# Splitting and transposing the normalized x of the feed-forward part in SBUF and on a DMA queue in place of TensorE and PSUM

**Profiler page.** One profiled execution on the slowest core, in us unless ns is written; L12 is line 12 of the kernel. 1 busy time (PEld: TensorE's weight loads), 2 busy tenths in 40 slices (PEclk: granted clock), 3 DMA queues, 4 the chain that ended last, 5 costly groups with the idle time before them and its releaser, 6 DMA issues.

```text
span 857.7 us, 15796 instructions
## 1 busy us (share of the span) xinstructions
PE 824.9 (96%) x5872; PEld 503.7 (59%) x5872; DVE 722.9 (84%) x1058; ACT 413.2 (48%) x675; POOL 407.1 (47%) x304
## 2 busy tenths in 40 slices
PE   5889999999999999989999999999999999999996
PEld 4578777777777788644444544544544445445443
DVE  7798999999999989868949959779689598697795
ACT  2366554443333344445545455365365454553750
POOL 2320007988888800024626537347256365372471
PEclk9899999999999999999999999999999999999998
DMA  8056440112111000000000000000000000000001
GB/s 285 2 196 232 171 161 26 50 52 70 49 49 49 0 0 1 2 1 1 1 0 13 37 1 13 38 0 24 25 0 37 12 12 37 0 24 24 1 37 62
DMA packets 16545, 38.53 MB, mean 45 GB/s; under 512 B 1664, under 2 KB 2176, under 8 KB 16512
## 3 DMA queue, kind: packets, MB, share of 16 engines
q1 hardware_dynamic: 16512, 38.09, 12.5%
HBM read 29.69 MB, written 8.39 MB: 44 GB/s over the span
## 4 chain that ended last, share of the span: by engine, by line
PE 55%; DVE 0%; DMA 0%; DVEq 0%; issue 0%; SPq 0%
PE R L1096 26%; PE Z L1085 26%; PE SB L1110 2%; PE SB L1077 1%; PE XB L1077 1%; PE XB L1118 0%; DMA out<-ob 0%; DVE ob L1237 0%; PE SB L1125 0%; PE XB L1126 0%; DVE t L1223 0%; DVEq L1010 0%; DVE gr L1227 0%; SPq L1016 0%; DVEq L1236 0%
## 5 line engine op out<-in xcount | busy, mean ns | idle before, releaser
L1096 PE MATMUL R<-wt,gw 128*128 128x512 f16 x1024 | 236.7, 379 | 0.0
L1051 POOL TENSOR_TENSOR s<-s,sq 128x512 f32<-128x512 f32 x112 | 161.1, 1439 | 128.1 <-ACT sq L1174 128.0
L1163 ACT ACTIVATE gf<-Z 128x512 f32<-128x512 f32 x128 | 75.7, 591 | 213.7 <-PE Z L1085 213.7
L1096 PEld LDWEIGHTS R<-wt,gw 128*128 128x128 f16 x1024 | 100.1, 98 | 113.2 <-issue 0.8
L1200 DVE SCALAR_TENSOR_TENSOR gw<-gf,wsc,gw 128x512 f16<-128x512 f32 x128 | 124.1, 970 | 46.6 <-ACT gw L1169 46.5
L1208 DVE TENSOR_TENSOR s<-s,gf 128x512 f32<-128x512 f32 x112 | 144.9, 1294 | 0.6
L1085 PE MATMUL Z<-g_xt,wt 128*128 128x512 f16 x512 | 117.9, 379 | 1.1 <-PEq L562 1.1
L1085 PE MATMUL Z<-g_xt_odd,wt 128*128 128x512 f16 x512 | 117.7, 379 | 0.0
L1169 ACT ACTIVATE gw<-gf,wsc 128x512 f16<-128x512 f32 x128 | 92.4, 722 | 4.4
L681 PE MATMUL psum<-wo,ot 128*128 128x512 f16 x384 | 88.2, 379 | 5.8 <-DVE ot L852 5.8
L196 PE MATMUL psum<-xt,wq 128*128 128x256 f16 x768 | 91.4, 273 | 0.6 <-DVE pr L952 0.6
(11 more groups left out here) (148 smaller groups left out, 1121.9 us busy)
## 6 DMA issues: line engine op xcount, KB each, us to landing
xs<-x SPq DMA_DIRECT2D x16, 512.0 KB, 5.5
wt<-w_ffn SPq DMA_DIRECT2D x8, 1024.0 KB, 5.2
wc<-w_ffn SPq DMA_DIRECT2D x16, 512.0 KB, 3.2
out<-ob SPq DMA_DIRECT2D x32, 256.0 KB, 2.0
wt<-wk_t SPq DMA_DIRECT2D x1, 1024.0 KB, 6.4
wt<-wq_t SPq DMA_DIRECT2D x1, 1024.0 KB, 8.5
wt<-wv_t SPq DMA_DIRECT2D x1, 1024.0 KB, 11.5
wt<-wo_t SPq DMA_DIRECT2D x1, 1024.0 KB, 13.5
```

Of the source, the lines that this page charges most:

```text
L1051: g_.tensor_tensor(s12[:, 1], s12[:, 1], sq[:, h % 4], ALU.add).then_inc(s2_done, 1)
L1096: last = mm(R[tt][:, :], gw[:, a, h, tt * P:(tt + 1) * P], wpr[:, h, :], start=(h == 0 and a == 0), stop=(h == HB - 1 and a == 1))
L1163: a_.activation(gf[:, h % GR], Z[h % NZ][:, :], ACT.Gelu, scale=1.0 / X_SCALE).then_inc(gelu_done, 1)
```

**Timings so far.**

| | us |
|---|---|
| time, median of 3 runs | 860.88 |
| the profiled execution's own time | 859.85 |
| its span in the trace | 857.7 |
| PE (TensorE) busy | 824.9 (96%) |
| DVE (VectorE) busy | 722.9 (84%) |
| ACT (ScalarE) busy | 413.2 (48%) |
| POOL (GpSimd) busy | 407.1 (47%) |
| `down` matmuls (L1096), 1024 | 236.7, no idle time before them |
| `up` matmuls (L1085), 1024 | 235.6, 1.1 idle before them |
| TensorE transposes of x in this stage (L1077), 112 | 16.8 |

**Reference program.**

```python
def layernorm(x, w, b, eps=LN_EPS):
    mu = jnp.mean(x, axis=-1, keepdims=True)
    var = jnp.mean((x - mu) ** 2, axis=-1, keepdims=True)
    return (x - mu) * jax.lax.rsqrt(var + eps) * w + b
h = jnp.einsum('btd,hd->bth', x, absmean(W_fc))      # d = 512, h = 2048, weights -1, 0, 1
h = jax.nn.gelu(h, approximate=False)
h = layernorm(h, ln_w, ln_b)
return jnp.einsum('bth,dh->btd', h, absmean(W_proj))
...
x = x + jnp.tanh(g_xattn[0]) * _L0_xattn_ref(_layernorm(x, axis=-1), ctx_1024, ...)
x = x + jnp.tanh(g_ffn[0]) * _L0_ffn_ref(_layernorm(x, axis=-1), ...)      # x is (2, 2048, 512)
```

**Patch.** TensorE no longer transposes x in this stage. ScalarE copies `g_xn` to a float16 high half in SBUF, VectorE subtracts that from `g_xn` for the low half, both in a buffer `xh` for two tiles, and SyncE's queue starts a DMA transpose for each half of each tile, into the same `g_xts` as before (groups 1 to 7; group 0 is prepared as before). ScalarE waits for the transposes of two tiles earlier before it refills `xh`, and VectorE's next `scale_group` waits for its own subtraction. The store loop of SyncE is unrolled and the transposes stand between the stores. `colsum` and `pick` move into `t1` to free SBUF.

```diff
+            xh = sb(ffn, "xh", [P, 2, 2, D], f16)
...
                 def _(sp):
-                    with sp.Fori(0, NG) as g:
+                    def turn(g, tt):
+                        n = GT * (g - 1) + tt + 1
+                        if tt == 0 and g > 1:
+                            sp.wait_ge(z_prod, HB * (g - 1))
+                        sp.wait_ge(xh_ready, n)
+                        sp.dma_start_transpose(g_xts[g % 2][:, 0, :, tt * P:(tt + 1) * P], xh[:, 0, tt % 2, :]).then_inc(x_turned[tt % 2], 16)
+                        sp.wait_ge(xl_ready, n)
+                        sp.dma_start_transpose(g_xts[g % 2][:, 1, :, tt * P:(tt + 1) * P], xh[:, 1, tt % 2, :]).then_inc(x_turned[tt % 2], 16)
...
+                    for g in range(NG + 1):
                         for tt in range(GT):
-                            sp.wait_ge(ob_ready, GT * g + tt + 1)
-                            sp.dma_start(out_v[:, ds(2 * g + tt // 2, 1), tt % 2, :],
-                                         ob[:, tt % 2:tt % 2 + 1, :]).then_inc(stored[tt % 2], 16)
+                            if g:
+                                store(g - 1, tt)
+                            if g + 1 < NG:
+                                turn(g + 1, tt)
...
-                        for k in range(DB):
-                            last = nc.tensor.transpose(XT_BANKS[tt][:, k * P:(k + 1) * P], g_xn[:, tt, k * P:(k + 1) * P], ident[:])
-                        last.then_inc(g_xt_prod, 1)
...
-                            if not final and n in (3, 5, 7, 9):
-                                transpose_x(g + 1, (n - 3) // 2, first)
...
-                        pe.wait_ge(g_xt_ready, GT * g + GT)
+                        if first:
+                            pe.wait_ge(g_xt_ready, GT)
+                        else:
+                            pe.wait_ge(x_turned[0], 16 * GT * g)
+                            pe.wait_ge(x_turned[1], 16 * GT * g)
...
-                    def x_high(g, par, tt):
-                        act.wait_ge(g_xt_prod, GT * g + tt + 1)
-                        a_.copy(g_xts[par][:, 0, :, tt * P:(tt + 1) * P],
-                                XT_BANKS[tt][:, :].rearrange("p (k n) -> p k n", k=DB)).then_inc(g_xt_hi, 1)
+                    def x_high(g, tt, first):
+                        act.wait_ge(g_xn_ready, GT * g + tt + 1)
+                        if not (first and tt < 2):
+                            act.wait_ge(x_turned[tt % 2], 16 * GT * (g - 1) + 32 * (tt // 2))
+                        a_.copy(xh[:, 0, tt % 2, :], g_xn[:, tt, :]).then_inc(xh_ready, 1)
...
-                    def x_low(g, par, tt):
-                        dve.wait_ge(g_xt_hi, GT * g + tt + 1)
-                        v.tensor_tensor(g_xts[par][:, 1, :, tt * P:(tt + 1) * P],
-                                        XT_BANKS[tt][:, :].rearrange("p (k n) -> p k n", k=DB),
-                                        g_xts[par][:, 0, :, tt * P:(tt + 1) * P], ALU.subtract).then_inc(g_xt_ready, 1)
+                    def x_low(g, tt):
+                        dve.wait_ge(xh_ready, GT * (g - 1) + tt + 1)
+                        v.tensor_tensor(xh[:, 1, tt % 2, :], g_xn[:, tt, :], xh[:, 0, tt % 2, :], ALU.subtract).then_inc(xl_ready, 1)
...
                                 if norm_ahead:
+                                    dve.wait_ge(xl_ready, GT * g + (h - 9) // 2 + 1)
                                     scale_group(g + 2, ((h - 9) // 2,))
```

More of the change, by code:

```diff
@@ L976, in build @@
             gw = sb(ffn, "gw", [P, 2, HB, GT * P], f16)
-            colsum = sb(ffn, "colsum", [6, D])
-            pick = sb(ffn, "pick", [6, 2, P])
             cw = sb(ffn, "cw", [P, D])
@@ L987, in build @@
             t1 = sb(ffn, "t1", [P, GT, D])
+            colsum = t1[0:6, 0, :]
+            pick = t1[0:6, 1, 0:2 * P].rearrange("p (a n) -> p a n", a=2)
             ob = sb(ffn, "ob", [P, 2, D])
@@ L992, in build @@
             SB = bank(ffn, "SB")
-            XT_BANKS = (XB, SB, XB, SB)
             (picked, c6, c6_out, cwb, c_done,
              z_prod, gelu_done, sq_done, s1_done, s2_done, gw_hi, gw_ready, r_prod, st_prod, sseq, ge_ready, grs_ready,
-             r_read, fin, ob_ready, sums_out, x_biased) = (sem("f_" + n) for n in (
+             r_read, fin, ob_ready, sums_out, x_biased, xh_ready, xl_ready) = (sem("f_" + n) for n in (
                 "pick_made", "column_sums", "column_sums_out", "column_sums_bcast", "consts_done",
@@ L1000, in build @@
                 "sq_done", "s1_done", "s2_done", "gw_hi", "gw_ready", "r_product", "stats_product", "stats_seq", "ge_ready",
-                "grs_ready", "r_read", "final_seq", "ob_ready", "sums_out", "x_biased"))
+                "grs_ready", "r_read", "final_seq", "ob_ready", "sums_out", "x_biased", "x_hi", "x_lo"))
+            x_turned = [sem("f_x_turned0"), sem("f_x_turned1")]
             stored = [sem("f_stored0"), sem("f_stored1")]
@@ L1012, in _, with store @@
                 def _(sp):
-                    with sp.Fori(0, NG) as g:
+                    def turn(g, tt):
[6 more added lines that the diff above has]
+                        sp.dma_start_transpose(g_xts[g % 2][:, 1, :, tt * P:(tt + 1) * P], xh[:, 1, tt % 2, :]).then_inc(x_turned[tt % 2], 16)
+                    def store(g, tt):
+                        sp.wait_ge(ob_ready, GT * g + tt + 1)
+                        sp.dma_start(out_v[:, 2 * g + tt // 2:2 * g + tt // 2 + 1, tt % 2, :],
+                                     ob[:, tt % 2:tt % 2 + 1, :]).then_inc(stored[tt % 2], 16)
+                    for g in range(NG + 1):
                         for tt in range(GT):
-                            sp.wait_ge(ob_ready, GT * g + tt + 1)
-                            sp.dma_start(out_v[:, ds(2 * g + tt // 2, 1), tt % 2, :],
-                                         ob[:, tt % 2:tt % 2 + 1, :]).then_inc(stored[tt % 2], 16)
+                            if g:
+                                store(g - 1, tt)
+                            if g + 1 < NG:
+                                turn(g + 1, tt)
                     for k in range(2):
@@ L1023, in _ @@
                     g_ = nc.gpsimd
-                    g_.memset(pick[:], 1.0).then_inc(picked, 1)
+                    g_.memset(pick, 1.0).then_inc(picked, 1)
                     pool.wait_ge(picked, 1)
@@ L1099, in down, with token_sums @@
                             last.then_inc(r_prod, 1)
-                    def token_sums(g, final):
+                    def token_sums(g, first):
                         pe.wait_ge(s1_done, HB * g + HB)
                         pe.wait_ge(s2_done, HB * g + HB)
-                        if final:
+                        if first:
+                            pe.wait_ge(c_done, 1)
+                        else:
                             pe.wait_ge(sums_out, g)
-                        else:
-                            pe.wait_ge(g_xt_ready, GT * g + 2 * GT)
                         for k in range(2):
@@ L1124, in spread_sums, with group @@
                         pe.wait_ge(picked, 2)
-                        mm(SB[:, :], pick[:, 0, :], colsum[:], start=True, stop=True)
-                        mm(XB[:, :], pick[:, 1, :], colsum[:], start=True, stop=True).then_inc(cwb, 1)
-                    def group(g, par, first=False, final=False):
-                        pe.wait_ge(g_xt_ready, GT * g + GT)
+                        mm(SB[:, :], pick[:, 0, :], colsum, start=True, stop=True)
+                        mm(XB[:, :], pick[:, 1, :], colsum, start=True, stop=True).then_inc(cwb, 1)
+                    def group(g, par, first=False):
+                        if first:
+                            pe.wait_ge(g_xt_ready, GT)
+                        else:
+                            pe.wait_ge(x_turned[0], 16 * GT * g)
+                            pe.wait_ge(x_turned[1], 16 * GT * g)
                         for h in range(LEAD):
@@ L1140, in group @@
                                 spread_sums()
-                            if not final and n in (3, 5, 7, 9):
-                                transpose_x(g + 1, (n - 3) // 2, first)
                             if n == 12:
-                                token_sums(g, final)
+                                token_sums(g, first)
                     group(0, 0, first=True)
                     in_pairs(pe, group, NG - 2)
-                    group(NG - 1, (NG - 1) % 2, final=True)
+                    group(NG - 1, (NG - 1) % 2)
                 @block.scalar
@@ L1181, in group @@
                             if not final and h in (9, 11, 13, 15):
-                                x_high(g + 1, 1 - par, (h - 9) // 2)
+                                x_high(g + 1, (h - 9) // 2, first)
                     group(0, 0, first=True)
@@ L1249, in group @@
                                 dve.wait_ge(c6, 1)
-                                v.tensor_copy(colsum[:], XB[0:6, :]).then_inc(c6_out, 1)
```

(4 more changed lines are left out.)

**Estimate beforehand.** TensorE was taken to bound the feed-forward stage, VectorE the five middle groups once TensorE's transposes left. About nothing there plus 1.7 us each from groups 0 and 6 made some 4 us less: 857.0 us, range 848.5 to 873.

**Outcome.** New time over old: 1.0025, so close to no change.

The changed kernel takes 862.03 us (median of 17 runs, 861.33 to 863.89), the kernel before 860.23 us (median of 17 runs, 859.27 to 861.21). The ratio is 1.0025, with a 95% interval of 1.0018 to 1.0032: slower by 0.25%, about 2 us, where 857.0 us had been forecast.

What follows compares the result with a forecast made beforehand.

Steps and rivals of the forecast that it cites:

- what the transposes cost TensorE: Feed-forward stage, TensorE's queue: 0.44 us per tile, 12.3 us over seven groups of four tiles; 848.6 us if all returned.
- VectorE's small slack and the slower subtraction: Last weighted half, last quarter of `down`: about 1.1 us slack; one of three subtractions meets GpSimd, for about 1 us.
- in the five middle groups ... about nothing is won: Feed-forward groups 1 to 5: VectorE then sets the pace, so TensorE's 1.7 us a group brings about no gain.
- groups 0 and 6: First and last feed-forward groups, without output tiles to finish or normalization ahead: each wins its 1.7 us.
- just in time: DMA transposes before the next group's `up`: 3.3 us beside 2.0 us to landing, done at 613 to 615, needed near 614.8.
- The danger of 5 us each, one after the other: Rival: eight serial DMA transposes take 40 us, TensorE waits about 11 us a group, time near 925 us; slower overall 0.33.

**Why the prediction was right or wrong.**

**The main cause of the result.** The change took 1.75 us a group out of TensorE's queue, but in the five middle groups of the feed-forward stage VectorE then sets the pace, and the change made VectorE itself late. The first low-half subtraction of a group read an operand in PSUM and took 0.68 us; with both inputs in SBUF it runs beside GpSimd and takes 1.75, and the scaling behind it 1.28 in place of 0.89. VectorE's last weighted half of a group became 1.84 us later in its group (ready at 50.88 us, before at 49.04), and it had been only 1.05 us early. So the middle groups went from 58.70 to 59.56 us. With only the subtractions' first operand moved back to PSUM (a bank with old contents), everything else as changed, the kernel took 855.06 us (0.9956 of before, 0.9939 to 0.9973), so the operand's place decides between a loss and a gain. With GpSimd's four bias additions a group left out and VectorE unchanged it took 847.26 us (0.9865, 0.9849 to 0.9882), which gives back the 12.3 us that the transposes were worth, give or take a microsecond. So what ate the gain is VectorE's contention with GpSimd.

**Right: what the transposes cost TensorE.** 0.44 us for each of 28 tiles, 12.3 us, was forecast; without the bias additions the middle groups became 1.75 us shorter, four times 0.44.

**Right: VectorE's small slack and the slower subtraction.** It was forecast that VectorE's last weighted half of a group was 1.1 us ahead of TensorE at step 12 of `down`, the first that needs it, that one subtraction of three would meet GpSimd, and that this would cost about 1 us. It did: 1.07 us for that instruction, and 1.00 us a group when only its operand was put back in PSUM.

**Wrong: "in the five middle groups ... about nothing is won".** This is the term that failed. The forecast set 1 us of delay of VectorE against 1.1 us of slack; the delay was 1.84, and each middle group lost 0.86 us, 4.3 us in all. Three things had been left out:

- The instruction after the subtraction, the scaling of x, is stretched more than before (1.28 to 1.37 us in three of a group's four, where it had been 0.53 to 1.12). With the first subtraction it makes VectorE 1.7 us later from that point, not 1.
- The slack was read at step 12 only. At step 8 of `down`, which needs the half of block 11, it was 1.5 us (the half was ready 37.8 us into the group, TensorE came at 39.30). TensorE came 1.31 us sooner and VectorE 1.7 later, so TensorE waited 1.54 us there and lost its lead. VectorE never stood idle for more than 0.04 us between the two steps, so its delay went on to step 12.
- Which operations meet GpSimd was taken as fixed. It depends on the phase of the engines. The last weighting of a group had started 0.04 us ahead of GpSimd's last sum and took 0.74 us; in the changed kernel it comes 0.54 us behind the start of that sum and takes 1.75. Even with no subtraction at all the kernel took 850.66 us, where about 846 would have been the full return, because a middle group still lost 0.94 us at step 12 to one such meeting.

**Wrong in size: groups 0 and 6.** Each was to win 1.7 us; they won 1.09 and 1.17, since step 12 waits there too, by 0.66 and 0.57 us. Summed from the trace: 4.3 us lost, 2.3 won, and 0.5 at the stage's start and end make 2.5 us of span, where the forecast had a gain of 4 us.

**Not the cause: the DMA transposes.** The forecast had them just in time (an estimate of 512 pieces and 3.3 us beside 2.0 us). The queue shows 544 packets each ((46976 - 16512) / 56), but they landed in 2.5 us from issue to the end, and no `up` waited. The danger of 5 us each, one after the other, did not exist. With all transposes in place and GpSimd's bias additions left out, the kernel ran at 847.26 us.

The Trainium skill, GPSIMD Engine Reference, section Specifications, says that GpSimd's SBUF interfaces are shared with VectorE, with contention for VectorE instructions that have two SBUF inputs or run in a two-port performance mode. By that rule the subtraction from PSUM is exempt and the one from SBUF is not. The traces agree: 0.68 us beside GpSimd with one input in SBUF, 1.75 with two. The scaling has one SBUF input and takes 0.53 to 0.55 us alone and up to 1.57 beside GpSimd; that would fit the rule's second half, but no run here shows in which mode it ran.

**What to carry to other kernels.**

Moving work off the busiest engine gives back only what the next engine allows, so read that engine's slack at every point where the first one waits for it, not only the last; here slacks of 1.5 and 1.05 us stood against 1.31 and 1.75 us of TensorE's lead, before VectorE itself became later. When a tile moves from PSUM to SBUF, look at which VectorE instructions now read both inputs from SBUF while GpSimd is busy: price each at its contended duration, with what stands behind it, and expect the meetings to move when the pace changes. A transpose by the DMA queue was cheap here; what it forced on VectorE was not.

**What the runs showed of the hardware.**

- While GpSimd does one 128x512 float32 addition after another, VectorE's two-input operations take turns with it: both take about 1.7 us and start 1.68 us apart, where alone they take 0.68 to 0.76 (VectorE) and 1.25 to 1.3 (GpSimd). It is a step of about 1 us for most meetings, not a gradual slowdown. It hit a VectorE operation that started behind GpSimd's (1.75 us at 607.89, GpSimd's at 607.35) and spared one that was first (0.74 us at 606.09, GpSimd's at 606.13 and 2.42 us long). Within 0.1 us the order of the recorded starts does not tell which one is stretched: 0.68 us at 603.96 behind GpSimd's at 603.90, but 1.76 us at 582.53 behind GpSimd's at 582.45 without the bias additions.
- Shortening VectorE's work among GpSimd's additions made nothing earlier: the weighted half of block 11 was ready 37.8 us into a middle group in the kernel before, with a PSUM operand in the subtraction, and with no subtraction at all. With four of GpSimd's additions gone it was ready at 33.5 us.
- A DMA transpose of 128x512 float16 within SBUF took SyncE's queue 1.19 to 1.46 us to issue (median 1.2) and 2.5 us from issue to landing, 544 packets each; 56 of them beside 32 stores of 256 KB left the stores' landing at 2.1 us (2.0 before).
- TensorE work of 1.75 us put into a group that waits 2.58 us for VectorE still cost 0.2 to 0.4 us, since the order in which VectorE and GpSimd met had changed.
